# Two-layer graph attention on one core: the seven tiles of layer 2 that ScalarE fetched row by row go to GpSimd's gathers

## The chip, the core and the metric

One core of a Trainium2 chip runs the whole kernel in one launch. The metric is the device time of that launch in microseconds (us). A profile of one further execution shows what each engine did: PE is TensorE, ACT is ScalarE, DVE is VectorE, POOL is GpSimd, SP is SyncE. "ACTq" and "SPq" rows are transfers that the sequencer of ScalarE or SyncE issues.

## What is computed

```python
def _egat_conv(x, e, src, dst, W_ni, W_nj, W_fij, W_node, attn):
    f = (x @ W_ni.T)[src] + (x @ W_nj.T)[dst] + e @ W_fij.T
    f = jax.nn.leaky_relu(f, negative_slope=0.2)
    score = f @ attn
    m = jax.ops.segment_max(score, dst, num_segments=N)
    a = jnp.exp(score - m[dst])
    a = a / jax.ops.segment_sum(a, dst, num_segments=N)[dst]
    h_out = jax.ops.segment_sum((x @ W_node.T)[src] * a[:, None], dst, num_segments=N)
    return (h_out, f)

h0, h1 = _egat_conv(x, edge_attr_128, src, dst, ...layer 1...)
h0 = jax.nn.relu(h0) + x
h1 = jax.nn.relu(h1) + edge_attr_128
h0b, _ = _egat_conv(h0, h1, src, dst, ...layer 2...)
out = layernorm(x + h0b + x)
```

There are 6,250 nodes and 106,250 edges, sorted by `dst`; every feature row has 128 float32 numbers. The line that matters here is `[src]`: for each edge, the row of its source node has to be fetched from a table in the chip's memory, and the rows come in no order.

## The kernel before, in words

Edges are worked on in tiles of 128. Four tiles are a group (`TG`), eight groups are a chunk (`GC`), and there are 26 chunks (`CH`), run through twice, once for each layer. A row of the table is 1 KB: the node's features and its product with `W_ni`. The gathered rows of a chunk stand in one of three buffers `xsrc[b]`, with b = chunk mod 3 (`XB`).

One group is one *slot*, and each engine's program is written out slot by slot. In slot n of layer 2:

- POOL fetches the four tiles of some later group by four indirect transfers (line 586, "gathers"), 128 rows each. The list of rows comes from `idx_slot`. Before it refills a group of `xsrc` it waits until that group's last reader, three chunks back, is through (`num_made`).
- PE makes `z` (`z_sum`): the edge features by `W_fij` (line 868), the gathered rows turned over and added (line 889), the destination's part picked by a one-hot (line 893). It then makes the scores of the slot before (line 909) and the weighted sums of the slot 13 back (`partial`, line 920, `LAG` = 13). The end of a `partial` is what lets POOL refill.
- ACT multiplies `z` by the slope into `zc` (line 712). DVE takes the larger of both as `fT` (line 1393), from which the next scores are made. So the chain within a slot goes PE line 893, ACT line 712, DVE line 1393, PE line 909. PE may run ahead by one slot, since `z` and `zc` have two buffers each: `z_sum` of slot n waits for `fT` of slot n-2.
- Once a chunk, the softmax steps run through DVE, PE and ACT.

A group of chunk c is gathered after the `partial` of the same group in chunk c-3, 13 slots after that chunk's `z`, and is read 24 slots after it; that leaves 11 slots between.

In layer 2, ACT fetches one tile in every third chunk in POOL's place: tile 31 of chunks 5, 8, 11, 14, 17, 20 and 23 (`AIDED` = 7). It reads the 128 row numbers (`line`), takes 5 to 7 of them a slot into registers (line 748), and for each of them issues a transfer of one 1 KB row into `stage` (line 752). That goes on over 21 of 24 slots. In the other three (groups 4 to 6 of each third chunk) it fetches the next `line` (line 735), waits for all 128 rows and copies `stage` into `xsrc` in one transfer (line 739). In each slot the rows stand behind `zc` in ACT's program, and so ahead of the next slot's `zc`:

```python
if turn == 2 and g == GC - 2 and reached(u, 0):
    act.wait_ge(L.rows_in, u * (16 * P) + 16 * P)
    act.wait_ge(L.num_made, c * GC - GC)
    act.dma_start(xsrc[AID_AT % XB][:, TC - 1, :], stage[:, :]).then_inc(L.aided_in, 16)
...
for p, row in enumerate(rows):
    act.dma_start(stage[at + p:at + p + 1, :], L.table[bass.ds(row, 1), :]).then_inc(L.rows_in, 16)
```

Layer 1 has no such rows: there POOL gathers every tile. ACT makes the one-hot of line 893 there in two operations (lines 758 and 764), which DVE makes in layer 2 (line 1275). All of this is the kernel's `narrow` way, the one that these inputs take; the other one, with loops, stands in the program too.

Of the kernel before, what the change touches and what calls it, by code (L numbers as in the profile page):

```python
# [4 lines left out]
N, E, D = 6250, 106250, 128  # L5
P = 128
TG = 4
GC = 8
# [9 lines left out]
XB = 3  # L18
# [19 lines left out]
NEAR_AT[0] = (0, 1)  # L38
TILES = -(-E // P)
SHORT = NT - TILES  # L40
AIDED = (CH - XB) // XB
AID_AT = 2 * XB - 1
IN_RANGE = "src lies in [0, N)"
ROWS_AT = [5, 7, 5, 6, 7, 6, 6, 7]


def first_row(turn, g):

    before = 0 if turn == 0 else ROWS_AT[GC - 1] + (turn - 1) * sum(ROWS_AT)
    at = before + (0 if turn == 0 else sum(ROWS_AT[0:g]))  # L50
    return at, max(0, min(ROWS_AT[g], P - at))


class Layer:


    def __init__(self, sem, gathered, n, edges_in, proj, table, h1_out):
# [39 lines left out]
        self.out_made = sem(f"out_made{n}") if h1_out is None else None  # L97
        self.ni_copied = sem(f"ni_copied{n}") if h1_out is not None else None
        self.slab_stored = sem(f"slab_stored{n}")
        self.line_in = sem(f"line_in{n}") if h1_out is None else None  # L100
        self.rows_in = sem(f"rows_in{n}") if h1_out is None else None
        self.aided_in = sem(f"aided_in{n}") if h1_out is None else None
        self.proj_stored = sem(f"proj_stored{n}") if h1_out is not None else None


# [35 lines left out]
        eng.wait_ge(sem, value)  # L141


def program(nc, eT, xT, xrows, idxC, idxR, idxE, dstT, dstC, dst8, ends, w_fij1, w_ni1, w_nj1, w_node1, attn1,
            w_fij2, w_ni2, w_nj2, w_node2, attn2, out):
    f32, bf16, i32 = mybir.dt.float32, mybir.dt.bfloat16, mybir.dt.int32
    ALU, ACT = mybir.AluOpType, mybir.ActivationFunctionType
# [11 lines left out]
    with ctx:  # L159
        def sb(name, shape, dt=f32):  # L160
            return ctx.enter_context(nc.sbuf_tensor(name, shape, dt))
# [4 lines left out]
        def sem(name):  # L166
            return ctx.enter_context(nc.semaphore(name))
# [34 lines left out]


        window = [sb(f"window{g}", [P, 3 * TG, P], bf16) for g in range(GS // 2)]
        stage = sb("stage", [P, 2 * P])
        line = sb("line", [1, P], i32)
        rel_bc = [sb(f"rel_bc{g}", [P, W], bf16) for g in range(GS)]
        xsrc = [sb(f"xsrc{b}", [P, TC, 2 * P]) for b in range(XB)]
        node_of = sb("node_of", [P, 4], i32)
# [83 lines left out]


        pe_passed, dve_passed, pool_passed = sem("pe_passed"), sem("dve_passed"), sem("pool_passed")
        sp_passed, act_passed = sem("sp_passed"), sem("act_passed")
        const_in = sem("const_in")
        idx_in = [sem(f"idx_in{b}") for b in range(XB)]
        graph_in = sem("graph_in")
# [256 lines left out]
        def _(pool):  # L556
# [10 lines left out]
            def layer(L):  # L567
                def chunk(c, b, again, rounds):
                    x_only = L.n == 1 and isinstance(c, int) and c < 2
                    table, width = (xrows, P) if x_only else (L.table, 2 * P)  # L570

                    pool.wait_ge(idx_in[b], (rounds + (L.uses_before[b] + 1)) * 16)
                    pool.sem_inc(pool_passed, 1)
                    for g in range(GC):
                        if L.n == 2 and isinstance(c, int) and c == XB - 1:
                            if g < SPEC // TG:
                                continue
                            if g * TG == TC - AT_END:
                                pool.wait_ge(near_made, 2 * AT_END)
                        if again:  # L580
                            pool.wait_ge(L.num_made, (c - XB) * GC + g + 1)
                            pool.sem_inc(pool_passed, 1)
                        ends = isinstance(c, int) and c == CH - 1 and g == GC - 1
                        aided = L.n == 2 and XB <= c < XB + AIDED * XB and b == AID_AT % XB and g == GC - 1
                        for i in range(g * TG, g * TG + TG - (SHORT if ends else aided)):
                            pool.indirect_dma_start(  # L586
                                xsrc[b][:, i, 0:width], None, table,
                                bass.IndirectOffsetOnAxis(ap=idx_slot[b][:, i:i + 1], axis=0)
                            ).then_inc(L.gathered[b][g], 16)

                for c in range(XB):
                    if L.n == 1 and c == 2:
                        pool.wait_ge(x_copied, 32)
                        for q in range(4):
                            pool.wait_ge(p_ni_stored[q], 16 * slot_uses[q])
                    if L.n == 1 and c == 2:
                        pool.wait_ge(p_made, NS)
                        for q in range(4):
                            pool.wait_ge(p_parts.stored[q], 16 * slot_uses[q])
                    chunk(c, c, False, 0)  # L600
                for c in range(XB, CH):
                    chunk(c, c % XB, True, c // XB)
# [22 lines left out]
        def _(act):  # L625
# [75 lines left out]
                              ).then_inc(L.proj_stored, 16)  # L701

            def layer(L, narrow):
                def slot(c, g, front, soft, aid):
                    n, s = c * GC + g, g % 2
                    ahead_made = L.n == 1 and front and not (isinstance(c, int) and n == NG - 1)
                    if ahead_made:
# [19 lines left out]
                            {3: slab_std, 5: slab_out, 6: slab_store}[g](L, c - 3)  # L727
                    if L.n == 1 and isinstance(c, int) and n < 2 * GC - 1:
                        copy_rows(n + 1, 1 - s)
                    if L.n == 2 and aid is not None:  # L730
                        aided_rows(*aid, c, g)

                def aided_rows(turn, u, begins, c, g):
                    if turn == 2 and g == GC - 3 and begins:
                        act.dma_start(line[:, :], idxR[bass.ds(u + 1, 1), :]).then_inc(L.line_in, 16)
                    if turn == 2 and g == GC - 2 and reached(u, 0):
                        act.wait_ge(L.rows_in, u * (16 * P) + 16 * P)
                        act.wait_ge(L.num_made, c * GC - GC)
                        act.dma_start(xsrc[AID_AT % XB][:, TC - 1, :], stage[:, :]).then_inc(L.aided_in, 16)
                    if turn == 2 and g == GC - 1 and begins:  # L740
                        above(act, L.aided_in, u * 16 + 16)
                        act.wait_ge(L.line_in, u * 16 + 32)
                        act.sem_inc(act_passed, 1)
                    turn, begun = (0, begins) if turn == 2 and g == GC - 1 else (turn + 1, reached(u, 0))
                    at, count = first_row(turn, g)
                    if not begun or count == 0:
                        return
                    _, rows = nc.values_load_multi_w_load_instructions(  # L748
                        line[0:1, at:at + count], engines=(ACT_,), min_val=0, max_val=N - 1,
                        skip_runtime_bounds_check_because=IN_RANGE)  # L750
                    for p, row in enumerate(rows):
                        act.dma_start(stage[at + p:at + p + 1, :], L.table[bass.ds(row, 1), :]).then_inc(L.rows_in, 16)  # L752

                def gap(c, g):
                    n, s, q = c * GC + g, g % 2, g % GS
# [13 lines left out]
                    above(act, L.z_made, n - 1)  # L769
                    nc.scalar.copy(xsT[s][:, :], bXT[:, :]).then_inc(L.xt_copied, 1)  # L770

                def turn(c, front, soft, aid=None):
                    for g in range(GC):
                        slot(c, g, front, soft, aid)

                def whole_slab(k):
                    if L.n == 1:
# [11 lines left out]
                turn(0, True, False)  # L789
                if L.n == 2:  # L790
                    act.wait_ge(L1.slab_stored, 16 * CH)
                turn(1, True, True, (2, -1, True))
                turn(2, True, True, (0, 0, False))
                turn(3, True, True, (1, 0, False))
                if narrow:
                    for j in range(AIDED - 1):
                        turn(j * XB + 4, True, True, (2, j, True))
                        turn(j * XB + 5, True, True, (0, j + 1, False))
                        turn(j * XB + 6, True, True, (1, j + 1, False))
                else:  # L800
                    with act.Fori(0, AIDED - 1) as j:
                        turn(j * XB + 4, True, True, (2, j, True))
                        turn(j * XB + 5, True, True, (0, j + 1, False))
                        turn(j * XB + 6, True, True, (1, j + 1, False))
                c = (AIDED - 1) * XB + 4
                turn(c, True, True, (2, AIDED - 1, False))
                for c in range(c + 1, CH):
                    turn(c, True, True)
                turn(CH, False, True)
                turn(CH + 1, False, False)  # L810
                if not narrow:
# [23 lines left out]
        def _(pe):  # L835
# [15 lines left out]
            def layer(L, narrow):  # L851
# [11 lines left out]
                def z_sum(c, g, b, rounds):  # L863
# [8 lines left out]
                    else:  # L872
# [5 lines left out]
                            uses = rounds + L.uses_before[b]  # L878
                        if L.n == 2 and isinstance(c, int) and c == XB - 1 and g < SPEC // TG:
                            pe.wait_ge(fixed, (g + 1) * TG)  # L880
                        elif L.n == 2 and b == AID_AT % XB and g == GC - 1:
                            above(pe, L.aided_in, rounds * 16)
                            pe.sem_inc(pe_passed, 1)
                            earlier = (L.uses_before[b] + 1) * (16 * TG)
                            pe.wait_ge(L.gathered[b][g], rounds * (16 * (TG - 1)) + earlier)
                        else:
                            pe.wait_ge(L.gathered[b][g], uses * (16 * TG) - 16 * short)
                        for i in range(TG):
# [627 lines left out]
```

## Time and profile before

| | |
|---|---|
| three runs | 2773.43 us median (2773.43 to 2773.54) |
| the profiled execution | 2773.36 us, of which 2771.5 us from its first to its last instruction |
| PE busy | 76% of the span |
| POOL busy | 57% |
| DVE busy | 49% |
| ACT busy | 24% |
| granted TensorE clock, mean | 0.80 of full speed |

Issuing transfers and loading registers are not counted as busy: ACT's 24% are its arithmetic alone. Layer 1 runs from about 130 us to 1420 us of the span and layer 2 from there to the end.

### The profile page before, as it was taken

How to read it: one execution, taken by the hardware profiler on the slowest of the kernel's cores; microseconds unless marked ns; L12 is line 12 of the kernel's file. 1: busy time of each engine (PE TensorE's matmuls, PEld its weight loads, DVE VectorE, ACT ScalarE, POOL GpSimd, SP SyncE). 2: the span in 40 equal slices, each digit the busy share in tenths (PEclk: the TensorE clock that was granted, in tenths of full speed). 3: DMA queues.
4: the chain of work that ended last, by engine and by line, in shares of the span. 5: the costliest groups of instructions: out<-in, count | busy, mean ns of one | idle time of the engine just before them, and what ended most of it. 6: DMA issues, size and time to landing. Idle time of an engine off the chain costs nothing.

```text
span 2771.5 us, 39534 instructions
## 1 busy us (share of the span) xinstructions
PE 2094.6 (76%) x10816; PEld 1439.4 (52%) x10816; DVE 1350.8 (49%) x4574; ACT 671.4 (24%) x1260; POOL 1589.1 (57%) x1664
## 2 busy tenths in 40 slices
PE   3378788877778777787963877776877878777788
PEld 2235555555555555555642655554545555555556
DVE  3335555555555555555621545444444445444456
ACT  0243333333333333233300111112111111121212
POOL 7326666666666666666264466665665656566650
PEclk7688787787878888778965987887887878778778
DMA  6647677676777767767543555555555555555551
GB/s 191 196 146 213 205 216 216 208 215 209 216 210 217 214 206 210 211 209 221 181 115 99 144 161 165 160 169 150 164 163 155 160 157 166 163 155 164 160 154 45
DMA packets 352470, 490.54 MB, mean 177 GB/s; under 512 B 115219, under 2 KB 217924, under 8 KB 352092
## 3 DMA queue, kind: packets, MB, share of 16 engines
q1 hardware_dynamic: 236803, 249.78, 30.1%
q0 software_dynamic: 78416, 212.69, 26.4%
q10 hardware_dynamic: 37017, 25.40, 3.1%
q8 instruction: 92, 1.51, 0.2%
q14 instruction: 142, 1.16, 0.1%
HBM read 409.00 MB, written 81.38 MB: 177 GB/s over the span
## 4 chain that ended last, share of the span: by engine, by line
PE 36%; issue 19%; DVE 17%; another core or an unknown queue 17%; ACTq 8%; ACT 2%; DVEq 1%; DMA 1%; SPq 0%
PE pair L920 9%; PE bSC L909 8%; PE pair L868 8%; ACTq L752 5%; DVE fT L1393 4%; PE pair L889 4%; DVE h L1396 2%; PE pair L893 2%; DVE amat L1241 2%; ACTq L748 2%; ACT zc L712 1%; DVE numT L1258 1%; PE bX L974 1%; PE bXT L954 1%
## 5 line engine op out<-in xcount | busy, mean ns | idle before, releaser
L586 POOL DMA_INDIRECT xsrc<-h_table,idx_slot x804 | 770.6, 958 | 512.4 <-issue 216.3
L586 POOL DMA_INDIRECT xsrc<-x_table,idx_slot x767 | 734.4, 957 | 506.2 <-issue 250.2
L712 ACT ACTIVATE zc<-pair 128x512 f32<-128x512 f32 x416 | 248.1, 596 | 1803.5 <-remote 788.8
L909 PE MATMUL bSC<-fT,attn_at 128*32 128x128 f32 x3328 | 531.0, 311 | 110.0 <-issue 51.3
L868 PE MATMUL pair<-edge_in,wts 128*128 128x512 f32 x832 | 558.7, 758 | 16.9 <-DMA window<-proj 9.6
L920 PE MATMUL pair<-amat,xsrc 128*128 128x42 f32 x3328 | 521.9, 313 | 17.2 <-issue 15.7
L920 PEld LDWEIGHTS pair<-amat,xsrc 128*128 128x128 f32 x3328 | 487.1, 222 | 88.5 <-issue 77.6
L1393 DVE TENSOR_TENSOR fT<-pair,zc 128x512 f32<-128x512 f32 x416 | 285.7, 687 | 474.7 <-issue 280.6
L909 PEld LDWEIGHTS bSC<-fT,attn_at 128*32 128x32 f32 x3328 | 377.6, 124 | 245.8 <-issue 163.0
L889 PEld LDWEIGHTS pair<-ident,xsrc 128*128 128x128 f32 x1600 | 241.5, 165 | 300.6 <-issue 298.4
L889 PE MATMUL pair<-ident,xsrc 128*128 128x128 f32 x1600 | 294.5, 313 | 20.0 <-issue 19.4
L893 PE MATMUL pair<-onehot,window 128*128 128x512 bf16 x416 | 184.0, 442 | 60.9 <-issue 51.9
L1258 DVE TENSOR_TENSOR numT<-numT,pair 128x42 f32 x416 | 78.6, 189 | 247.1 <-remote 123.9
L868 PEld LDWEIGHTS pair<-edge_in,wts 128*128 128x128 f32 x832 | 151.1, 225 | 21.6 <-DMA window<-proj 10.0
L758 ACT ACTIVATE onehot<-rel_bc,less_win 128x512 bf16<-128x512 bf16 x208 | 148.7, 715 | 27.2 <-DMA window<-proj 13.6
L764 ACT ACTIVATE onehot<-onehot,ones 128x512 bf16<-128x512 bf16 x208 | 148.2, 713 | 0.0
L1241 DVE TENSOR_TENSOR amat<-iota_row,relc 128x168 f32<-128x168 f32 x416 | 139.3, 335 | 15.3 <-DVE numT L1258 0.8
L1243 DVE TENSOR_TENSOR amat<-amat,wcol 128x168 f32<-128x168 f32 x416 | 139.4, 335 | 14.4
L1396 DVE SCALAR_TENSOR_TENSOR h<-pair,edge_in 128x512 f32<-128x512 f32 x208 | 141.4, 680 | 0.0
L929 PE MATMUL bSM<-ident,scanF 32*1 32x32 f32 x104 | 20.0, 192 | 110.1 <-issue 61.2
L845 PE MATMUL pair<-wts,xsrc 128*128 128x256 f32 x104 | 36.8, 524 | 70.5 <-issue 40.8
L1275 DVE TENSOR_SCALAR onehot<-rel_bc,iota_win 128x512 bf16<-128x512 bf16 x208 | 73.4, 353 | 31.0 <-issue 27.5
(169 smaller groups left out, 1468.2 us busy)
## 6 DMA issues: line engine op xcount, KB each, us to landing
edge_in<-eT SPq DMA_DIRECT2D x208, 256.0 KB
rel_bc<-relrow_g SPq DMA_DIRECT2D x416, 128.0 KB
h1T<-h SPq DMA_DIRECT2D x208, 256.0 KB
edge_in<-h1T SPq DMA_DIRECT2D x208, 256.0 KB
stage<-h_table ACTq DMA_DIRECT2D x896, 1.0 KB
window<-proj SPq DMA_DIRECT2D x416, 32.0 KB
xsrc<-h_table,idx_slot POOLq DMA_INDIRECT x824
xsrc<-x_table,idx_slot POOLq DMA_INDIRECT x767
```

What stands on the lines that cost most here:

```text
L586: pool.indirect_dma_start(xsrc[b][:, i, 0:width], None, table, bass.IndirectOffsetOnAxis(ap=idx_slot[b][:, i:i + 1], axis=0)).then_inc(L.g ...
L712: nc.scalar.mul(zc[s][:, :], bZ[s][:, :], SLOPE).then_inc(L.z_scaled, 1)
L758: nc.scalar.activation(onehot[s][:, :], rel_bc[q][:, :], ACT.Abs, bias=(less_win if narrow else less_col)[:, 0:1]).then_inc(L.gap_made, 1)
L764: nc.scalar.activation(onehot[s][:, :], onehot[s][:, :], ACT.Relu, bias=ones[:, 0:1], scale=-1.0).then_inc(L.onehot_made, 1)
L868: mm(bZ[s][:, :], fij, edge_in[q][:, :], start=True, stop=False)
L889: mm(bZ[s][:, i * P:i * P + P], xsrc[b][:, g * TG + i, P:2 * P], ident[:, :], start=False, stop=False, is_transpose=True, skip_group_check ...
L893: last = mm(bZ[s][:, :], window[q % 2][:, q // 2, :], onehot[s][:, :], start=False, stop=True)
L909: last = mm(bSC[0:TC, 0:P], attn_at[:, L.n - 1, TC - 1 - t:2 * TC - 1 - t], fT[s][:, i * P:i * P + P], start=t == 0, stop=t == TC - 1)
L920: last = mm(bAG[s][:, 0:WIN], rows, amat[s][:, i, 0:WIN], start=i == 0, stop=i == TG - 1)
L1241: step(v.tensor_tensor(a, iota_row[:, 0:WIN].unsqueeze(1).broadcast_to(shape), of(relc), ALU.is_equal))
L1393: v.tensor_tensor(fT[s][:, :], bZ[s][:, :], zc[s][:, :], ALU.max).then_inc(L.f_made, 1)
L1396: v.scalar_tensor_tensor(h1[q][:, :], bZ[s][:, :], 0.0, edge_in[q][:, :], ALU.max, ALU.add).then_inc(L.h1_made, 1)
```

## The change

ACT's rows go, with `line`, `stage`, their semaphores and the input `idxR`; POOL gathers all 32 tiles of those seven chunks; PE's `z_sum` then waits for the gather alone.

```diff
-AIDED = (CH - XB) // XB
-AID_AT = 2 * XB - 1
-ROWS_AT = [5, 7, 5, 6, 7, 6, 6, 7]
...
-                        aided = L.n == 2 and XB <= c < XB + AIDED * XB and b == AID_AT % XB and g == GC - 1
-                        for i in range(g * TG, g * TG + TG - (SHORT if ends else aided)):
+                        for i in range(g * TG, g * TG + TG - (SHORT if ends else 0)):
                             pool.indirect_dma_start(
                                 xsrc[b][:, i, 0:width], None, table,
...
-                    if L.n == 2 and aid is not None:
-                        aided_rows(*aid, c, g)
-
-                def aided_rows(turn, u, begins, c, g):
-                    if turn == 2 and g == GC - 3 and begins:
-                        act.dma_start(line[:, :], idxR[bass.ds(u + 1, 1), :]).then_inc(L.line_in, 16)
...
-                turn(1, True, True, (2, -1, True))
-                turn(2, True, True, (0, 0, False))
-                turn(3, True, True, (1, 0, False))
+                for c in range(1, 4):
+                    turn(c, True, True)
...
-                        elif L.n == 2 and b == AID_AT % XB and g == GC - 1:
-                            above(pe, L.aided_in, rounds * 16)
-                            pe.sem_inc(pe_passed, 1)
-                            earlier = (L.uses_before[b] + 1) * (16 * TG)
-                            pe.wait_ge(L.gathered[b][g], rounds * (16 * (TG - 1)) + earlier)
                         else:
                             pe.wait_ge(L.gathered[b][g], uses * (16 * TG) - 16 * short)
```

On ACT, around the first slots of layer 2 in which it fetches rows, the order before shows between one `zc` and the next a register load (TENSOR_LOAD) and then, for each row, a register step (ISA) and a transfer:

```order
L752 DMA stage<-h_table 1x256
L712 ACTIVATE zc<-pair 128x512
L718 COPY score_sb<-bSC 32x128
L748 TENSOR_LOAD line
L752 ISA
L752 DMA stage<-h_table 1x256
```

The same place in the changed kernel, where the line numbers are smaller (712 is 695, 718 is 701, 721 is 704):

```order
L705 ACTIVATE ecar<-ecar 1x1
L695 ACTIVATE zc<-pair 128x512 x6
L701 COPY score_sb<-bSC 32x128
L695 ACTIVATE zc<-pair 128x512 x2
L704 ACTIVATE aexp<-seg 32x128
L705 ACTIVATE ecar<-ecar 1x1
```

Nothing has moved against anything else: what stood between the `zc` of neighbouring slots for the rows is gone. On POOL, at the end of chunk 5, the last group's gathers before (`xsrc2` is the buffer with b = 2):

```order
L586 DMA xsrc2<-h0_table,idx_slot2 128x256 [waits num_made2]
L586 DMA xsrc2<-h0_table,idx_slot2 128x256 x2
L586 DMA xsrc0<-h0_table,idx_slot0 128x256 [waits idx_in0,num_made2]
L586 DMA xsrc0<-h0_table,idx_slot0 128x256 x3
L586 DMA xsrc0<-h0_table,idx_slot0 128x256 [waits num_made2]
```

and now:

```order
L569 DMA xsrc2<-h0_table,idx_slot2 128x256 [waits num_made2]
L569 DMA xsrc2<-h0_table,idx_slot2 128x256 x3
L569 DMA xsrc0<-h0_table,idx_slot0 128x256 [waits idx_in0,num_made2]
L569 DMA xsrc0<-h0_table,idx_slot0 128x256 x3
L569 DMA xsrc0<-h0_table,idx_slot0 128x256 [waits num_made2]
```

That group has a fourth gather now, ahead of chunk 6; the same is so in the other six chunks, and nowhere else on POOL.

## Rows read from the trace of the kernel before

**Rows 1.** The page: busy time of engines, and the chain that ended last.

```profile
PE 2094.6 (76%) x10816; PEld 1439.4 (52%) x10816; DVE 1350.8 (49%) x4574; ACT 671.4 (24%) x1260; POOL 1589.1 (57%) x1664
PE 36%; issue 19%; DVE 17%; another core or an unknown queue 17%; ACTq 8%; ACT 2%; DVEq 1%; DMA 1%; SPq 0%
```

**Rows 2.** Windows: layer 1, layer 2 with rows, layer 2 after the last row.

```profile
core 0: us, PE busy (x) PEld busy (x) DVE busy (x) ACT busy (x) POOL busy (x), PEclk, DMA share, GB/s
400.00:1200.00 800.00, 641.13 (x3353) 440.88 (x3352) 419.27 (x1353) 264.23 (x508) 503.27 (x526) 0.81 0.71 213
1620.00:2570.00 950.00, 729.09 (x3832) 500.88 (x3830) 452.69 (x1686) 167.30 (x304) 581.29 (x606) 0.81 0.56 161
2580.00:2690.00 110.00, 88.62 (x445) 61.06 (x444) 54.14 (x203) 20.58 (x36) 67.61 (x71) 0.76 0.55 161
```

**Rows 3.** DMA issues in 1620 to 2570 us: issuer, count, KB each.

```profile
stage<-h_table ACTq DMA_DIRECT2D x821, 1.0 KB
xsrc<-h_table,idx_slot POOLq DMA_INDIRECT x606
xsrc<-stage ACTq DMA_DIRECT2D x6, 128.0 KB
line<-idxR ACTq DMA_DIRECT2D x6, 0.5 KB
```

**Rows 4.** Timeline of ACT in layer 2: start, us, instruction, idle before it.

```profile
1974.28 5.29 ACTq L752 DMA_DIRECT2D stage<-h_table  x7
1979.62 0.60 ACT L712 ACTIVATE zc<-pair 128x512 f32<-128x512 f32 x1 [6.65 <-issue]
...
1997.45 0.60 ACT L712 ACTIVATE zc<-pair 128x512 f32<-128x512 f32 x1 [4.15 <-PE pair L893]
...
2001.05 0.60 ACT L712 ACTIVATE zc<-pair 128x512 f32<-128x512 f32 x1 [2.30 <-PE pair L893]
```

**Rows 5.** Timeline of PE: the end of `z` that the first `zc` waits for.

```profile
1975.60 0.63 PE L893 MATMUL pair<-onehot,window 128*128 128x512 bf16 x1
```

**Rows 6.** Line 712's answer, who waited for it: 400 to 1200, 1620 to 2570, 2580 to 2690 us.

```profile
  DVE fT L1393: 17.6, 11
...
  DVE fT L1393: 71.8, 32
...
  DVE fT L1393: 5.5, 4
```

**Rows 7.** Groups by line, PE's scores: 400 to 1200, then 1620 to 2570 us.

```profile
L909 PE MATMUL bSC<-fT,attn_at 128*32 128x128 f32 x1048 | 170.4, 314 | 9.3 <-issue 8.0 <-DVE fT L1393 1.3
...
L909 PE MATMUL bSC<-fT,attn_at 128*32 128x128 f32 x1224 | 196.6, 314 | 67.0 <-DVE fT L1393 39.1 <-ACT score_sb L718 13.9 <-issue 13.6
```

**Rows 8.** Groups by line, POOL's gathers: 1620 to 2570, then 2580 to 2690 us.

```profile
L586 POOL DMA_INDIRECT xsrc<-h_table,idx_slot x606 | 581.6, 960 | 368.8 <-issue 160.5 <-remote 126.7 <-PE pair L920 81.6
...
L586 POOL DMA_INDIRECT xsrc<-h_table,idx_slot x71 | 67.8, 955 | 43.8 <-issue 18.6 <-remote 16.5 <-PE pair L920 8.8
```

**Rows 9.** Timeline of POOL: chunk 3's first gather, a run of twelve, the last gather.

```profile
1555.94 0.94 POOL L586 DMA_INDIRECT xsrc<-h_table,idx_slot  x1 [2.75 <-PE pair L920]
1557.19 0.94 POOL L586 DMA_INDIRECT xsrc<-h_table,idx_slot  x1 [0.30 <-issue]
...
2616.21 0.94 POOL L586 DMA_INDIRECT xsrc<-h_table,idx_slot  x1 [2.45 <-remote]
...
2630.20 0.95 POOL L586 DMA_INDIRECT xsrc<-h_table,idx_slot  x1 [0.30 <-issue]
2634.22 0.94 POOL L586 DMA_INDIRECT xsrc<-h_table,idx_slot  x1 [3.07 <-remote]
...
2692.74 0.95 POOL L586 DMA_INDIRECT xsrc<-h_table,idx_slot  x1 [0.30 <-issue]
```

**Rows 10.** Timeline of PE and ACT within that run of twelve gathers.

```profile
2624.73 0.38 PE L893 MATMUL pair<-onehot,window 128*128 128x512 bf16 x1
...
2631.16 0.60 ACT L712 ACTIVATE zc<-pair 128x512 f32<-128x512 f32 x1 [8.20 <-remote]
```

**Rows 11.** Timeline of ACT in the last chunk, when POOL has ended.

```profile
2704.64 0.60 ACT L712 ACTIVATE zc<-pair 128x512 f32<-128x512 f32 x1 [3.21 <-PE pair L893]
...
2708.24 0.60 ACT L712 ACTIVATE zc<-pair 128x512 f32<-128x512 f32 x1 [2.35 <-PE pair L893]
2711.97 0.60 ACT L712 ACTIVATE zc<-pair 128x512 f32<-128x512 f32 x1 [3.14 <-PE pair L893]
```

More of the change, by code:

```diff
@@ L40 @@
 SHORT = NT - TILES
-AIDED = (CH - XB) // XB
-AID_AT = 2 * XB - 1
-IN_RANGE = "src lies in [0, N)"
-ROWS_AT = [5, 7, 5, 6, 7, 6, 6, 7]
[L47 to L51, printed above, removed]
 class Layer:
@@ L99, in __init__ @@
         self.slab_stored = sem(f"slab_stored{n}")
-        self.line_in = sem(f"line_in{n}") if h1_out is None else None
-        self.rows_in = sem(f"rows_in{n}") if h1_out is None else None
-        self.aided_in = sem(f"aided_in{n}") if h1_out is None else None
         self.proj_stored = sem(f"proj_stored{n}") if h1_out is not None else None
@@ L141, in above, with program @@
         eng.wait_ge(sem, value)
-def program(nc, eT, xT, xrows, idxC, idxR, idxE, dstT, dstC, dst8, ends, w_fij1, w_ni1, w_nj1, w_node1, attn1,
+def program(nc, eT, xT, xrows, idxC, idxE, dstT, dstC, dst8, ends, w_fij1, w_ni1, w_nj1, w_node1, attn1,
             w_fij2, w_ni2, w_nj2, w_node2, attn2, out):
@@ L204, in program @@
         window = [sb(f"window{g}", [P, 3 * TG, P], bf16) for g in range(GS // 2)]
-        stage = sb("stage", [P, 2 * P])
-        line = sb("line", [1, P], i32)
         rel_bc = [sb(f"rel_bc{g}", [P, W], bf16) for g in range(GS)]
@@ L295, in program @@
         pe_passed, dve_passed, pool_passed = sem("pe_passed"), sem("dve_passed"), sem("pool_passed")
-        sp_passed, act_passed = sem("sp_passed"), sem("act_passed")
+        sp_passed = sem("sp_passed")
         const_in = sem("const_in")
@@ L703, in layer, with slot @@
             def layer(L, narrow):
-                def slot(c, g, front, soft, aid):
+                def slot(c, g, front, soft):
                     n, s = c * GC + g, g % 2
@@ L729, in slot @@
                         copy_rows(n + 1, 1 - s)
-                    if L.n == 2 and aid is not None:
-                        aided_rows(*aid, c, g)
-                def aided_rows(turn, u, begins, c, g):
-                    if turn == 2 and g == GC - 3 and begins:
-                        act.dma_start(line[:, :], idxR[bass.ds(u + 1, 1), :]).then_inc(L.line_in, 16)
[L736 to L752, printed above, removed]
                 def gap(c, g):
@@ L770, in copy_rows, with turn @@
                     nc.scalar.copy(xsT[s][:, :], bXT[:, :]).then_inc(L.xt_copied, 1)
-                def turn(c, front, soft, aid=None):
+                def turn(c, front, soft):
                     for g in range(GC):
-                        slot(c, g, front, soft, aid)
+                        slot(c, g, front, soft)
                 def whole_slab(k):
@@ L791, in layer @@
                     act.wait_ge(L1.slab_stored, 16 * CH)
-                turn(1, True, True, (2, -1, True))
-                turn(2, True, True, (0, 0, False))
-                turn(3, True, True, (1, 0, False))
+                for c in range(1, 4):
+                    turn(c, True, True)
                 if narrow:
[L796 to L799, printed above, removed]
-                else:
[L801 to L808, printed above, removed]
+                    for c in range(4, CH - 1):
+                        turn(c, True, True)
+                else:
+                    with act.Fori(4, CH - 1) as c:
+                        turn(c, True, True)
+                turn(CH - 1, True, True)
                 turn(CH, False, True)
@@ L1497 @@
         "idxC": t(srcp.reshape(CH, TC, P).transpose(0, 2, 1)),
-        "idxR": t(srcp.reshape(CH, TC, P)[AID_AT:AID_AT + XB * AIDED:XB, TC - 1, :]),
         "idxE": t(srcp.reshape(CH, TC, P)[XB - 1, 0:SPEC].reshape(1, SPEC * P)),
```

## The prediction, made before the changed kernel ran

> **What bounds the kernel now.** I read the page first, then windows of the two layers, then who waits for whom at the links of a slot, and last the single gathers in time order.
>
> The page shows no engine that is full: PE is busy for 76% of the span, POOL for 57%, ACT for 24%, and 8% of the chain that ended last runs over transfers that ACT issues [rows 1]. That share is the case for the change. The windows put both layers beside each other: 800 us of layer 1, where POOL gathers every tile and ACT has no rows; 950 us of layer 2 with rows; and 110 us of layer 2 after the last row [rows 2]. In the 950 us ACT issues 821 single rows [rows 3], of 7 × 128 = 896 in all.
>
> What a row costs is seen in one slot. Seven row transfers hold ACT's sequencer from 1974.28 us for 5.29 us, and `zc` starts only at 1979.62 [rows 4], though PE ended `z` at 1975.60 + 0.63 = 1976.23 [rows 5]: `zc` is 3.4 us late. In slots without rows the same line waits for PE, as it should [rows 4]. The lateness travels down the chain of the slot. DVE waited 71.8 us for `zc` in the 950 us, against 17.6 us in the 800 us of layer 1 [rows 6]. PE stood 67.0 us ahead of its scores, 39.1 of them for DVE's `fT`; in layer 1 it was 9.3 and 1.3 [rows 7]. So ACT's rows do delay PE.
>
> But something else is in play. POOL's gathers go at 1.25 us start to start when nothing holds them (0.94 us and 0.30 us of issue) [rows 9]. The mean pace is slower: 950 / 606 = 1.568 us in layer 2 with rows, 800 / 526 = 1.521 us in layer 1, 110 / 71 = 1.549 us in layer 2 after the last row [rows 2]. The difference is the wait for a free group, which PE's `partial` gives: 126.7 + 81.6 = 208 us of the 950 [rows 8]. POOL waits for PE, PE is delayed, and the two go round as one loop. In this loop a second kind of stall exists that has nothing to do with rows. POOL makes twelve gathers without a break from 2616.21 us to 2630.20 + 0.95 = 2631.15 [rows 9]. PE's line 893 runs at 2624.73 + 0.38 = 2625.11, and its `zc` starts at 2631.16, with no row on ACT's queue: 6 us late, and free in the moment in which the run of gathers ends [rows 10]. Once POOL has ended for good, slots of the last chunk follow each other in 3.60 and 3.73 us [rows 11], where the 950 us hold 606 / 3.96 = 153 slots, 6.2 us each (95 gathers in a turn of 24 slots are 3.96 a slot). So without rows a slot is not at its least; the long runs of gathers cost it something also.
>
> **The change part by part.** *Removed:* the row transfers, register loads, `line` transfers and the copies of `stage`. Only the first two stand ahead of `zc` in most slots. The six copies and six `line` transfers of the window [rows 3] come in slots without rows; I cost them at nothing, and if each held a `zc` for as long as a row transfer is issued, 5.29 / 7 = 0.76 us, all fourteen would be 11 us, and that upper end lies within the range below [rows 4]. PE's extra wait for the copied tile goes too, at nothing: the copy is issued nine slots before PE reads the tile.
>
> *Added:* seven gathers on POOL, at 1.25 us each 8.8 us of its time [rows 9]. The cover is POOL's own 208 us of waiting per 950 [rows 8]; without it they would cost the full 8.8. Nor do they land late: a group is refilled 11 slots, 11 × 6.2 = 68 us, ahead of its use, and four gathers take 5 us.
>
> *The sum.* What lies between chunk 3's first gather at 1555.94 us and the last gather, which ends at 2692.74 + 0.95 = 2693.69, is the stretch that the change touches: 1137.75 us for 23 × 32 − 1 − 7 = 728 gathers (one tile is missing at the end of the edges), 1.563 us each [rows 9]. Afterwards it holds 735 gathers. The price that the trace does not show is the pace p of layer 2 without rows at length. Its nearest rows are the two stretches in which POOL gathers every tile and ACT has no rows: layer 1 with 1.521, and layer 2 after the last row with 1.549, a short one and at a lower granted clock (0.76 against 0.81 of full speed) [rows 2]. I take both together, 910 us for 597 gathers, 1.524 us. It stands close to layer 1 on purpose: there, too, all four engines do the work of a slot, DVE is busier (419.27 / 800 = 52% against 452.69 / 950 = 48%) and so is ACT (33% against 18%) [rows 2], so layer 2 without rows should be no slower. Then 735 × 1.524 = 1120.1 us, a gain of 17.6 us. The profiled execution took 2773.4 us, its span of 2771.5 and 1.9 around it, and the median is the same to 0.1; 2773.4 − 17.6 = 2755.8, so **2756 us**. The ends: p = 1.521 gives 1117.9 us, a gain of 20; p = 1.549 gives 1138.5 us, a loss of 0.8.
>
> Where the stall goes: with ACT early, `zc` waits for PE's line 893 again, `fT` follows, `partial` ends sooner, and POOL gets its free groups closer together. That means longer unbroken runs of gathers, and with them more of the stall seen in [rows 9, 10]. This is why I take 18 us and not the whole lateness of `zc`.
>
> **The rivals.** *The unaided pace is that of the short stretch.* If layer 2 has its own pace of 1.549 [rows 2], stalls in POOL's runs take the place of ACT's lateness one for one, and the time is 2774. For it: the 110 us are the same layer and the same code as the changed kernel. Against it: only 71 gathers, and the lower clock. What a measurement of this kernel can tell from no change is about 0.2%, 5.5 us, so this case covers 2768 to 2779, p from 1.5405 to 1.5555. That the rows were hidden anyway ends here too.
>
> *POOL's gathers set the pace, the other side.* If a gather's mean time in the loop stays 1.563 us, because runs of gathers hold back PE and PE holds back gathers, seven more cost 7 × 1.563 = 11 us: 735 × 1.563 = 1148.8, so 2784 us. It decides from p = 1.555 on. For it: the stall in [rows 10] ends with POOL's run, and POOL is the only engine that gets more to do. Against it: rows delay `zc` by 3.4 us in plain view, and layer 1 keeps 1.521 with every tile on POOL. The Trainium skill, page "Perfetto Trace Analysis", section "DMA Optimizations", speaks for this rival: where the making of descriptors is the bottleneck, seen as an engine solid with issue slices, transfers should be spread over SyncE, ScalarE and GpSimd, and this change does the opposite. By that rule the seven gathers would be paid in full; the trace does not bear out its condition, since POOL waits for PE in 208 us of 950 [rows 8].
>
> *All that ACT held up comes back.* DVE's wait for `zc` falls to layer 1's: 71.8 − 17.6 × 950 / 800 = 50.9 us less in 950 us [rows 6], 61 us over 1137.75 us, so 2712 us. PE's idle time ahead of the scores says about the same, 67.0 − 9.3 × 950 / 800 = 56 us [rows 7]. Against it: it asks for a pace of 1077 / 735 = 1.465 us, faster than any stretch with gathers in [rows 2], and for no new stall in POOL's runs.
>
> **How the numbers follow.** Forecast, a pace within 0.016 us of 1.524, 2744 to 2768 us: 0.57. The short stretch's pace, 2768 to 2779: 0.20. POOL's pace kept, about 2784: 0.17. Everything back, about 2712: 0.06. Faster by over 0.2% is the first and the last, 0.63; within 0.2% 0.20; slower 0.17. The range goes from 2735 (the forecast with p down to 1.496, some of the way to the last case) to 2785, which takes in the other side's price; left out are the last case and what lies beyond, somewhat over 1 in 10. The forecast's own range is 2744 to 2768.
>
> **What the profile of the changed kernel would show.** Rows of `stage` are gone, and ACT's part of the chain [rows 1] with them. The 3.4 us gaps ahead of `zc` under "issue" are gone. In the same 950 us DVE's wait for `zc` falls from 71.8 toward 21 us, PE's idle time ahead of its scores from 67 toward 11 to 30, and the gathers number 950 / 1.524, some 623 instead of 606. POOL's waits for PE stay well above zero. The prediction is wrong if `zc` comes late anyway: if "remote" waits as in [rows 10], ending with runs of gathers, take the room that "issue" had, and the pace stays at 1.549 or above. It is wrong the other way if those stalls do not grow and the pace falls under 1.50.

## The result, and the profile after

The changed kernel takes 2735.83 us (median of 9 runs, 2734.14 to 2741.83). The kernel before takes 2767.75 us over ten runs (2760.8 to 2773.54; the three runs shown ahead were at its upper end). The ratio is 0.9887, with a 95% interval of 0.9873 to 0.9902: 31 us of 2773 (27 to 35). The kernel before differs from chip to chip, with medians of 2766 to 2796 us in the experiments below, so times are compared as ratios to it on the same chip.

In the profiled executions the span fell from 2771.5 to 2734.2 us, 37.3 us. The view is the timeline of POOL: chunk 3's first gather, then the last one.

```profile
1555.97 0.95 POOL L569 DMA_INDIRECT xsrc<-h_table,idx_slot  x1 [2.73 <-PE pair L867]
...
2661.03 0.95 POOL L569 DMA_INDIRECT xsrc<-h_table,idx_slot  x1 [0.30 <-issue]
```

The stretch starts where it did before [rows 9]. It now lasts 2661.98 - 1555.97 = 1106.0 us for 735 gathers, 1.505 us each, where it lasted 1137.75: 31.7 us less, with more gathers in it. The rest, 5.6 us, came after the last gather (2734.2 - 2661.98 = 72.2 us against 77.8): PE had nine slots left at that point, where it had ten before.

The page and the windows of the changed kernel answer to [rows 1, 2]; the windows are 400 to 1200, 1620 to 2570 and 2580 to 2690 us, with the same columns.

```profile
PE 2087.6 (76%) x10816; PEld 1434.4 (52%) x10816; DVE 1341.3 (49%) x4574; ACT 667.9 (24%) x1260; POOL 1605.9 (59%) x1671
PE 35%; another core or an unknown queue 22%; DVE 21%; issue 18%; ACT 2%; DVEq 1%; ACTq 1%; DMA 1%; SPq 0%
```

```profile
400.00:1200.00 800.00, 639.28 (x3354) 439.37 (x3353) 419.54 (x1357) 265.71 (x512) 504.25 (x526) 0.81 0.71 212
1620.00:2570.00 950.00, 755.55 (x3972) 519.70 (x3972) 462.92 (x1746) 171.60 (x316) 611.62 (x631) 0.81 0.57 165
2580.00:2690.00 110.00, 94.25 (x525) 64.52 (x524) 64.54 (x248) 24.73 (x46) 53.69 (x55) 0.85 0.52 150
```

ACT's transfers fell from 8% of the chain to 1%, and 5% more stand under "another core or an unknown queue" (it was 17%). Layer 1 is as before, 526 gathers in 800 us. Layer 2 now has 631 gathers in 950 us, where it had 606.

The waits moved. First `zc` in 1620 to 2570 us (line 712 before, 695 after): what ended the idle time ahead of it on ACT (us, times), and who waited for it. Before:

```profile
  remote: 285.0, 43
  issue: 273.3, 67
```

After:

```profile
  remote: 479.1, 72
  PE pair L840: 173.2, 41
  issue: 101.1, 27
...
  DVE fT L1340: 15.3, 7
```

"issue", in which ACT was busy with its rows, fell by 172 us, and DVE's wait for `zc` from 71.8 us [rows 6] to 15.3. But "remote" rose by 194 us. The groups of PE's scores and of POOL's gathers in the same window answer to [rows 7, 8]:

```profile
L856 PE MATMUL bSC<-fT,attn_at 128*32 128x128 f32 x1272 | 202.4, 312 | 49.8 <-DVE fT L1340 21.1 <-ACT score_sb L701 15.1 <-issue 13.2
...
L569 POOL DMA_INDIRECT xsrc<-h_table,idx_slot x631 | 611.7, 969 | 338.7 <-issue 172.8 <-remote 104.7 <-PE pair L867 61.1
```

What "remote" is, the single instructions show. First POOL's timeline around a run of twelve gathers, with those between left out:

```profile
1713.91 1.08 POOL L569 DMA_INDIRECT xsrc<-h_table,idx_slot  x1 [2.83 <-remote]
...
1727.89 1.23 POOL L569 DMA_INDIRECT xsrc<-h_table,idx_slot  x1 [0.30 <-issue]
1731.87 0.95 POOL L569 DMA_INDIRECT xsrc<-h_table,idx_slot  x1 [2.74 <-remote]
```

Then three ends of `z` (line 840) and two ends of `partial` (line 867) on PE:

```profile
1714.02 0.63 PE L840 MATMUL pair<-onehot,window 128*128 128x512 bf16 x1
1718.81 0.38 PE L840 MATMUL pair<-onehot,window 128*128 128x512 bf16 x1
1722.92 0.38 PE L840 MATMUL pair<-onehot,window 128*128 128x512 bf16 x1
...
1716.51 1.09 PE L867 MATMUL pair<-amat,xsrc 128*128 128x42 f32 x8
1720.62 1.09 PE L867 MATMUL pair<-amat,xsrc 128*128 128x42 f32 x8
```

And `zc` on ACT:

```profile
1714.69 0.60 ACT L695 ACTIVATE zc<-pair 128x512 f32<-128x512 f32 x1 [0.74 <-PE pair L840]
1722.48 0.60 ACT L695 ACTIVATE zc<-pair 128x512 f32<-128x512 f32 x1 [7.20 <-remote]
1731.18 0.60 ACT L695 ACTIVATE zc<-pair 128x512 f32<-128x512 f32 x1 [5.42 <-remote]
```

The first `z` ends at 1714.65 and its `zc` starts 0.04 us later. The second ends at 1719.19, 5.3 us into the run, and `zc` starts 3.3 us later. The third ends at 1723.30, and its `zc` starts 7.9 us later, 2.1 us after the run's last gather has ended. POOL gets its next group no sooner, though the last `partial` ended at 1721.71. So the news of a finished matmul comes late while POOL gathers without a break, the third's only when the run is over. The profile models the ends of matmuls, so a matmul that itself ended late would look the same; but PE had begun 20 later matmuls between the end of the second `z` and the start of its `zc`.

Counted over 1600 to 2660 us, with a run being gathers that follow each other within 0.5 us: in runs of eight gathers, 19 of 19 `z` that ended 3 to 4 us into the run had their `zc` within 0.15 us; 13 of 13 that ended 8 to 9 us into it had it 2.5 to 4.5 us late; in runs of twelve, 23 of 23 that ended 9 to 10 us into it had it 7.7 to 8.2 us late. The time into the run is not the whole condition, though: of all 93 `z` that ended 5 us or more into a run 79 had their `zc` over 1 us late, and 14 did not, among them six that ended 8 to 9 us into runs of twelve. What sets those apart was not tried. Of the trace's semaphore events in 1560 to 2660 us, 166 of 578 updates by matmuls stand within 0.15 us behind the end of a matmul that makes them; of those by ACT and DVE all 911 do, and `zc` lasts 570 to 605 ns throughout, so its own end is not drawn out. After POOL's last gather 22 of 22 updates by `partial` do.

### The profile page after: what moved, and what is told of

The parts are those of the page before. It is cut to its first block, busy times and chain, and to the rows that moved or that the text cites. A ratio compares the mean times of both kernels' runs of the same rounds, so it can differ in the third digit from the quotient of the medians.

```text
span 2734.2 us, 36668 instructions
## 1 busy us (share of the span) xinstructions
PE 2087.6 (76%) x10816; PEld 1434.4 (52%) x10816; DVE 1341.3 (49%) x4574; ACT 667.9 (24%) x1260; POOL 1605.9 (59%) x1671
## 4 chain that ended last, share of the span: by engine, by line
PE 35%; another core or an unknown queue 22%; DVE 21%; issue 18%; ACT 2%; DVEq 1%; ACTq 1%; DMA 1%; SPq 0%
PE pair L867 9%; PE bSC L856 8%; PE pair L820 8%; DVE fT L1340 5%; PE pair L836 3%; DVE amat L1188 3%; DVE h L1343 2%; PE pair L840 2%; DVE numT L1205 1%; DVEq L1213 1%; DVE onehot L1222 1%; PE bXT L901 1%; DVE seg L1145 1%; DVE seg L1144 1%
## 5 line engine op out<-in xcount | busy, mean ns | idle before, releaser
L569 POOL DMA_INDIRECT xsrc<-h_table,idx_slot x811 | 785.6, 969 | 467.3 <-issue 223.6
L876 PEld LDWEIGHTS bSM<-ident,scanF 32*1 32x1 f32 x104 | 7.7, 74 | 168.0 <-issue 168.0
L840 PEld LDWEIGHTS pair<-onehot,window 128*128 128x128 bf16 x416 | 46.2, 111 | 88.9 <-issue 70.6
```

Source lines behind the costliest of these rows:

```text
L569: pool.indirect_dma_start(xsrc[b][:, i, 0:width], None, table, bass.IndirectOffsetOnAxis(ap=idx_slot[b][:, i:i + 1], axis=0)).then_inc(L.g ...
L840: last = mm(bZ[s][:, :], window[q % 2][:, q // 2, :], onehot[s][:, :], start=False, stop=True)
```

## The experiments

All but e2, e7 and e12 start from the changed kernel; "less than after" compares with its 0.9887.

**No rows and no gathers.**

```diff
+aided = L.n == 2 and XB <= c < XB + AIDED * XB and b == AID_AT % XB and g == GC - 1
-for i in range(g * TG, g * TG + TG - (SHORT if ends else 0)):
+for i in range(g * TG, g * TG + TG - (SHORT if ends else aided)):
...
```

> The changed kernel without the seven added gathers: tile 31 of the seven chunks is fetched by nobody (its old rows are used, so that part of the result is left out). The changed kernel took 0.9887 of before, 31 us less. Theory 1, the loop of POOL and PE sets the pace and each gather costs its place in it, 1.506 us in the changed kernel: another 7 x 1.506 = 10.5 us less, 41 to 42 us under before, 0.985. Rival, the seven gathers lie in POOL's waits and cost nothing: as the changed kernel, 31 us under before, 0.989.

Measured 0.9867 (0.9844 to 0.989). ACT's rows alone are worth 37 us of 2792 (31 to 44). The seven gathers cost the difference to after, 0.0020 or 5.6 us, in the middle between theory 1 and the rival; this run alone does not part them.

**Rows and gathers.** From the kernel before; ACT copies into a tile that nobody reads.

```diff
-for i in range(g * TG, g * TG + TG - (SHORT if ends else aided)):
+for i in range(g * TG, g * TG + TG - (SHORT if ends else 0)):
...
-act.dma_start(xsrc[AID_AT % XB][:, TC - 1, :], stage[:, :]).then_inc(L.aided_in, 16)
+act.dma_start(spare[:, :], stage[:, :]).then_inc(L.aided_in, 16)
...
```

> The kernel before, in which POOL gathers the seven tiles too, and ACT still fetches its 896 rows and copies them into a tile that nobody reads. Theory 1: seven more gathers at the pace of before, 7 x 1.563 = 11 us slower than before, 1.004. Rival, gathers are hidden: as before, 1.000. Either way the whole gain of the change belongs to ACT's rows if this is not faster than before; if it is faster by some us, PE's wait for the copied tile had a part in it.

Measured 1.0024 (1.0005 to 1.0044), 6.7 us slower (1.4 to 12.3). Gathers that are hidden in full are excluded by a little; 11 us lies inside.

**Half of the rows.** From the kernel before; the copy of `stage` moves half as much too.

```diff
 for p, row in enumerate(rows):
+    if (at + p) % 2:
+        continue
...
```

> The kernel before with half of ACT's row transfers: of the 5 to 7 rows of a slot every second one (all row numbers are still loaded into registers, and half of the seven tiles keeps old rows, so that part of the result is left out). POOL does not gather these tiles. If rows cost only when they last beyond the time in which ACT waits for PE anyway (3 x 0.76 = 2.3 us of a 6 us slot do not): the whole gain comes, as with no rows and no gathers, 0.985 to 0.989 of before. If every row costs alike: half of that, 0.993 to 0.994.

Measured 0.9931 (0.9914 to 0.9949), 19 us less than before: half of the 37 us. There is no free allowance of rows in a slot.

**Rows of one number.** From the kernel before; the copy of `stage` moves one number a row too.

```diff
-act.dma_start(xsrc[AID_AT % XB][:, TC - 1, :], stage[:, :]).then_inc(L.aided_in, 16)
+act.dma_start(xsrc[AID_AT % XB][:, TC - 1, 0:1], stage[:, 0:1]).then_inc(L.aided_in, 16)
...
-act.dma_start(stage[at + p:at + p + 1, :], L.table[bass.ds(row, 1), :]).then_inc(L.rows_in, 16)
+act.dma_start(stage[at + p:at + p + 1, 0:1], L.table[bass.ds(row, 1), 0:1]).then_inc(L.rows_in, 16)
```

> The kernel before, in which each of ACT's 896 row transfers moves one number in place of 256 (so the seven tiles keep old rows, and that part of the result is left out); the register loads, the issues and the waits are the same. POOL does not gather these tiles. If ACT's time for issuing is what a row costs: as before, 0.998 to 1.002. If the rows' own transfer costs (bytes on the DMA engines beside the gathers): as with no rows, 0.985 to 0.989.

Measured 0.9998 (0.9977 to 1.0019). A row costs as much with 4 bytes as with 1 KB. In 1620 to 2570 us "issue" ahead of `zc` keeps most of the 273.3 us of before (101.1 after), and DVE still waits for `zc` (71.8 before, 15.3 after):

```profile
  issue: 234.1, 58
...
  DVE fT L1393: 53.6, 22
...
stage<-h_table ACTq DMA_DIRECT2D x816, 0.0 KB
```

So the bytes are not the price of a row. By these waits it is ACT's time ahead of `zc`; rows that stand elsewhere in ACT's program, which would show it by itself, were not tried. The price is 37 us for 896 rows, 41 ns each, a small part of the 0.76 us for which each is issued.

**Two, and three, of four gathers.** From chunk 3 of layer 2 on.

```diff
+half = L.n == 2 and c >= XB
-for i in range(g * TG, g * TG + TG - (SHORT if ends else 0)):
+for i in range(g * TG, g * TG + (TG // 2 if half else TG - (SHORT if ends else 0))):
...
```

For three of four, `TG - 1` stands in place of `TG // 2`.

> The changed kernel, in which POOL gathers only two of the four tiles of each group from chunk 3 of layer 2 on (the other two keep old rows, so the result is left out): 368 gathers fewer in the stretch. Theory, gathers hold TensorE's updates up and the loop's pace is theirs: slots go from 6.0 us toward the 4.43 us that they take in the changed kernel while POOL waits (1508 to 1552 us), 184 slots by 0.9 to 1.5 us each, 165 to 280 us under the changed kernel, which is 0.9887 of before; so 0.89 to 0.93 of before. Rival, PE's own work and the chain of zc and fT set the slot and gathers are hidden: within 20 us of the changed kernel, 0.982 to 0.99.

> The changed kernel, in which POOL gathers three of the four tiles of each group from chunk 3 of layer 2 on (the fourth keeps old rows, so the result is left out): 183 gathers fewer. With two of four, 368 fewer gathers brought 395 us, 1.07 us each, and TensorE was busy for 96%. If each gather costs alike: 183 x 1.07 = 197 us, 0.918 of before. If a run has to last 5 us before updates come late, runs of three gathers (3.8 us) cost next to nothing, and nearly the whole 395 us comes, 0.85 to 0.87. If the price lies in the first gathers of a group: under 150 us, 0.935 or more.

Measured 0.8474 (0.8452 to 0.8496) and 0.9089 (0.9066 to 0.9113). Against after that is 395 us for 367 gathers (831 in layer 2 became 464), 1.08 us each, and 221 us for 183, 1.21 us each. The price is nearly the same at either count. The gain lies above the forecast for two of four, and near the first case for three of four. The second case there, runs of three gathers, was not put to the test: 51 of its 102 runs in 1620 to 2570 us are still of six or nine. The windows 1620 to 2200 us of after, of three of four and of two of four, with `zc`'s group in the first and the last:

```profile
1620.00:2200.00 580.00, 459.24 (x2409) 314.90 (x2408) 282.24 (x1061) 103.86 (x192) 373.40 (x386) 0.81 0.57 164
...
L695 ACT ACTIVATE zc<-pair 128x512 f32<-128x512 f32 x97 | 58.0, 598 | 465.9 <-remote 281.0 <-PE pair L840 119.9 <-issue 63.3
```

```profile
1620.00:2200.00 580.00, 510.94 (x3009) 357.65 (x3008) 354.31 (x1328) 132.74 (x240) 349.40 (x362) 0.89 0.61 178
```

```profile
1620.00:2200.00 580.00, 556.28 (x3640) 404.89 (x3694) 432.86 (x1629) 164.79 (x297) 288.87 (x296) 1.00 0.67 185
...
L696 ACT ACTIVATE zc<-pair 128x512 f32<-128x512 f32 x148 | 88.4, 597 | 406.7 <-issue 280.0 <-PE pair L845 105.9 <-remote 20.8
```

With two gathers a slot PE is busy for 556 of 580 us at a granted clock of 1.00, a slot takes 580 / 148 = 3.9 us, and "remote" is nearly gone (20.8 us against 281.0). So neither the chain through `zc` and `fT` nor PE's own work holds a slot at 6 us: gathers do. Two things went together here, though. The granted clock rose from 0.81 to 1.00, and with it PE's work of a slot fell from 459.24 / 97 = 4.7 us to 556.28 / 148 = 3.8, which is part of the 1.08 us; and PE, busy for 96%, may have kept the gain from being larger.

**Gathers of an eighth of the bytes.**

```diff
+w = 32 if L.n == 2 and c >= XB else width
-    xsrc[b][:, i, 0:width], None, table,
+    xsrc[b][:, i, 0:w], None, table if w == width else L.table.rearrange("n (k d) -> (n k) d", d=w),
```

> The changed kernel, in which each gather from chunk 3 of layer 2 on fetches 128 rows of 32 numbers in place of 256 (the rest keeps old numbers, so the result is left out): the same gathers with an eighth of the bytes. If the hold-up belongs to the gather as an instruction of POOL or to its 128 row transfers: as the changed kernel, 0.984 to 0.993 of before. If it belongs to the bytes that they move: as with half the gathers or better, 0.93 or less.

Measured 0.9894 (0.9871 to 0.9917), as after. It is the gather, or its 128 row transfers, that costs, not the bytes; which of the two was not tried.

**Gathers further apart.**

```diff
+if L.n == 2:
+    if pauses:
+        pool.wait_ge(spare_set, len(pauses))
+    nc.gpsimd.memset(spare[:, :], 0.0).then_inc(spare_set, 1)
+    pauses.append(1)
...
```

> The changed kernel with a memset of a 128x128 tile on POOL behind each gather of layer 2, which spaces gathers at about 1.4 to 1.5 us instead of 1.27. Theory 1a, the updates of matmuls are held up when gathers come faster than they are worked off: spaced ones hold up less, zc's late starts shrink, 40 us or more under the changed kernel. Theory 1b, every gather holds PE up by as much wherever it stands: POOL's own time grows by 811 x 0.2 = 160 us, of which its waits take a part, 0 to 100 us slower than the changed kernel. Rival, no hold-up by gathers: the spacing lies in POOL's waits, within 5 us of the changed kernel.

Measured 0.9889 (0.9866 to 0.9913), as after. The spacing grew less than meant, from 1.28 to 1.36 us, with longer runs and shorter pauses between them. Inconclusive on a wider spacing.

**A leaner start of layer 2.** In the changed kernel POOL makes 68 gathers in one run there, and `zc` on ACT reads:

```profile
1425.17 0.60 ACT L695 ACTIVATE zc<-pair 128x512 f32<-128x512 f32 x1 [2.18 <-issue]
1457.21 0.60 ACT L695 ACTIVATE zc<-pair 128x512 f32<-128x512 f32 x1 [31.45 <-remote]
1506.93 1.08 ACT L695 ACTIVATE zc<-pair 128x512 f32<-128x512 f32 x2 [49.12 <-remote]
```

Three kernels let POOL be only some groups ahead of PE, with this ahead of a group's gathers (a lead that grows from 3 to 11 in 40 groups; of 4 throughout; of 4 for three chunks, then one more a chunk):

```diff
+n = c * GC + g
+lead = min(11, 3 + max(0, n - GC) // 4)
+if L.n == 2 and lead < n < 8 * GC:
+    pool.wait_ge(L.z_made, n - lead)
...
```

> The changed kernel, in which POOL's gathers of the first eight chunks of layer 2 wait for PE's z_made (a lead of 3 groups that grows to 11), so that the run of 68 gathers at 1411 to 1497 us is cut. In that run TensorE's instructions stood 0.70 us apart and 3 slots took 85 us. Theory 1, a long run of gathers holds up the updates of matmuls: 30 to 45 us less than the changed kernel, 61 to 76 us under before, 0.973 to 0.978. Rival, PE waits there for something else (the end of layer 1, the near rows): within 5 us of the changed kernel, or slower, since POOL starts later.

> The changed kernel, in which POOL may be only four groups ahead of PE's z_made in all of layer 2, from its first group on. With a lead that grew from 3 to 11 the start of layer 2 became 14.5 us faster than in the changed kernel and held runs of 16 to 24 gathers still. If the length of runs is what counts: those shrink, 15 to 35 us under the changed kernel, 0.976 to 0.983 of before. Rival, a lead of four groups (24 us) is too short once updates come late, and PE waits for gathers: slower than the changed kernel, 0.99 to 1.02.

> The changed kernel, in which POOL may be four groups ahead of PE in the first three chunks of layer 2 and one group more with each later chunk, until the old limit holds. With a lead of four everywhere the eighth chunk was reached 32 us sooner than in the changed kernel, and 23 us of that were lost later, where each chunk took 50 us against 48.7. If both are kept apart: 25 to 32 us under the changed kernel, 0.976 to 0.980 of before. Rival, what is saved at the start is lost while the lead grows (longer runs of gathers to catch up): as with the lead that grew from 3 to 11 in 40 groups, 0.9835.

Measured 0.9835 (0.9812 to 0.9857), 0.9964 (0.9947 to 0.9982) and 0.9883 (0.9863 to 0.9904). All three fell short of their forecasts, and the second came out as its rival had it. Only the first is faster than after, by 0.5%; of the kernels here that compute the reference it has the lowest ratio, with the last one below inside its interval. Why the third gained nothing is read from the starts of the first `zc` of layer 2, of chunk 3 and of chunk 8, first after, then the third kernel, where the middle line holds two `zc` and the second of them is chunk 3's:

```profile
1422.39 0.60 ACT L695 ACTIVATE zc<-pair 128x512 f32<-128x512 f32 x1 [12.89 <-issue]
1615.88 0.60 ACT L695 ACTIVATE zc<-pair 128x512 f32<-128x512 f32 x1 [5.21 <-PE pair L840]
1857.15 0.60 ACT L695 ACTIVATE zc<-pair 128x512 f32<-128x512 f32 x1 [8.70 <-remote]
```

```profile
1422.82 0.60 ACT L700 ACTIVATE zc<-pair 128x512 f32<-128x512 f32 x1 [12.79 <-issue]
...
1570.36 1.09 ACT L700 ACTIVATE zc<-pair 128x512 f32<-128x512 f32 x2 [7.29 <-remote]
...
1851.06 0.60 ACT L700 ACTIVATE zc<-pair 128x512 f32<-128x512 f32 x1 [3.89 <-remote]
```

Its chunk 3 starts at 1570.86, 45 us sooner than after, but its chunk 8 only 6 us sooner: the five chunks between take 280 us against 241. What was saved at the start was given back in the chunks in which POOL regained its lead. Three runs of 16 gathers stand there (from 1627.4, 1675.3 and 1723.3 us), and after has none; that they are the cause is not shown.

**And layer 1.** The third kernel, with POOL's 32 gathers of chunk 2 in layer 1 let go one slot at a time.

```diff
+if L.n == 1 and c == 2:
+    pool.wait_ge(L.z_made, n - 2 * GC + 1)
...
```

> The same, and in layer 1 POOL's 32 gathers of chunk 2 (117 to 157 us, one run) wait for PE's slots one by one. In that run a slot of layer 1 took 26 us and the next 9.6, against 3.6 after it. If it was the run that held them: 10 to 20 us less than with layer 2 alone. Rival, these slots wait for the start of the pipeline: the same time as with layer 2 alone, within 4 us.

Measured 0.9846 (0.9824 to 0.9867), within the forecast. But the trace does not bear out the reason: from the first `zc` of layer 1 to that of layer 2 it takes 1295 us as with layer 2 alone (1297), and the difference lies in layer 2. Its cause stays open.

## Why the prediction came out too small

**Rows make `zc` late: right.** ACT's part of the chain went, "issue" ahead of `zc` fell by 172 us, and DVE's wait for `zc` came to 15.3 us, where 21 was forecast. Rows of one number show the same cost without the bytes.

**The size of the sum: the step that failed** is the pace of layer 2 without rows, p, taken from layer 1 and the short stretch together as 1.524 us. It was 1.505 in the profiled execution; the nine runs spread over 8 us, or 0.010 us a gather. The argument gave only that layer 2 "should be no slower" than layer 1, and the sum then took a value above layer 1's 1.521. In the terms of that sum, 735 x (1.563 - 1.524) = 28.7 us were given to the rows, and 7 x 1.563 = 10.9 us charged for the gathers. The runs put 37 us (31 to 44) in place of the first. In place of the second they put 5.6 us where the seven gathers were left out and 6.7 us (1.4 to 12.3) where they were added; at the price of two or three of four it would be 7.5 to 8.5 us (7 x 1.08 to 7 x 1.21). So mainly the rows were priced too low. 37 less 6.7 makes 30 us, where the ratio gives 31 (27 to 35). Not in the sum at all were the 5.6 us behind the last gather in the profiled execution. Why layer 2 keeps a pace 1% better than layer 1 was not tried.

**The cover of the gathers: wrong.** POOL's 208 us of waiting for PE [rows 8] were taken to hide seven gathers. They hide a part at most: rows with gathers cost 6.7 us more than rows alone (1.4 to 12.3), where the gathers' own time is 8.8. POOL's waits are not simply spare time: in the trace shown, news of finished matmuls comes out in them, and the wait after a run lasts 2.1 us on average after eight gathers and 2.9 us after twelve. In the sum this error went unseen, as p charged each gather in full.

**Where the stall goes: right in kind, off in size.** The time returned as "remote" ahead of `zc`, 194 us more of it, as was forecast from [rows 10]. The runs of gathers grew longer, as forecast too: of those that begin in 1620 to 2570 us 29 of 70 are of twelve, where it was 8 of 92. PE's idle time ahead of its scores fell only from 67.0 to 49.8 us; 11 to 30 were forecast.

**The rivals.** The short stretch's pace, 1.549, was not that of layer 2 without rows: 631 gathers in 950 us are at 1.506, and no 71 gathers in a row among them took over 1.541 us each. Taking the short stretch in moved p away from the result, if only by 0.003. POOL's pace kept, 2784 us, did not come. But its mechanism, gathers hold back PE, is the largest that the runs found: 1.08 us a gather. The rows merely cost more: a tile costs 37 / 7 = 5.3 us on ACT and about 1 us on POOL. The Trainium skill says in "Perfetto Trace Analysis", "DMA Optimizations", that balancing transfers over the engines that can issue them may help where making descriptors is the bottleneck. Its condition is not met here, as POOL is busy for 59% of the span, and taking transfers off ACT gained. That all of DVE's wait for `zc` comes back, 2712 us, did not happen: the wait fell by 56.5 us in 950, and the stretch by 31.7 us.

## What to carry to other kernels

Price a moved piece of work by leaving it out at both places, not by the moved engine's busy share: ACT was 24% busy and its rows cost 37 us, by the waits because each stood ahead of an operation that the next engine waits for. Waits of an engine that belongs to the loop which sets the pace are not to be counted as cover for more work on it. A start that is made faster by putting work off has to be read to the point where that work is caught up.

## What the runs showed of the hardware

Updates of matmuls mostly come late while GpSimd issues gathers without a break: of the `z` that ended 5 us or more into a run, 79 of 93 had their `zc` over 1 us late, and in the run shown the last came 2.1 us after it. The 911 updates of ScalarE and VectorE were not late. In the run of 68 gathers PE's matmuls themselves stand far apart, at starts that differ by multiples of 0.70 us; the columns are those of the timeline:

```profile
1465.60 0.58 PE L940 MATMUL bX<-h,h 121*128 121x256 f32 x1 [2.21 <-issue]
1467.70 0.59 PE L940 MATMUL bX<-h,h 121*128 121x256 f32 x1 [1.52 <-issue]
1469.80 0.59 PE L940 MATMUL bX<-nrows,h 128*128 128x256 f32 x1 [1.51 <-issue]
1472.60 0.59 PE L940 MATMUL bX<-nrows,h 128*128 128x256 f32 x1 [2.21 <-issue]
```

Neither a gather's bytes nor a row transfer's changed the time beyond the intervals (128 against 1024 bytes a row, 4 against 1024). What holds the updates back stays open.
